# A final gather folded into the expert blocks, blank rows written early, and a post-attention stage normalised on ScalarE

## What was changed

Each row scattered to `sorted_in` is now 516 values wide: the normed row, the doubled residual, alpha, the row's own number and padding. An expert block can so finish its rows: sum and statistics on VectorE, the root on ScalarE, the norm on GpSimd, and one indirect write that puts 128 rows to their places in the output. Blank rows carry a number past the end, which the write's bound drops. `finish` and `sorted_out` are gone. The blank rows are written in the middle of the attention stage. `attention_out` and `experts` are written out by chunk and by block instead of in loops; in `attention_out` ScalarE applies both norms as `scale * x + offset`, VectorE keeps the statistics, three buffers hold the attention's rows, and the weights of the experts are issued one per chunk, once the first three chunks are in.

```diff
# qkv_attention, GpSimd
+                pool.memset(blank[:, 0:2 * DM + 1], 0.0).then_inc(blank_set, 1)
+                pool.memset(blank[:, 2 * DM + 1:ROW], float(PAST)).then_inc(blank_set, 1)
...
+                    if j == NQD // 2:
+                        pool.wait_ge(blank_set, 2)
+                        pool.dma_start(D["sorted_in"].rearrange("(b p) n -> p b n", p=P),
+                                       blank[:].unsqueeze(1).to_broadcast([P, BLOCKS, ROW])).then_inc(blank_out, 16)
# attention_out, GpSimd
-                pool.dma_start(D["sorted_in"].rearrange("(b p) n -> p b n", p=P),
-                               zeros[:].unsqueeze(1).to_broadcast([P, BLOCKS, DM])).then_inc(zero_out, 16)
-                for e in range(E1):
-                    pool.dma_start(keep["w1"][:, e * KD:(e + 1) * KD, :],
-                                   D["w1"][e].rearrange("(k p) n -> p k n", p=P)).then_inc(keep["w1_in"], 16)
+                for r in range(RY):
+                    pool.wait_ge(ya_in[r], 16)
+                load_w1(0)
+                for i in range(NC):
+                    pool.wait_ge(x3_ready, (i + 1) * JT)
+                    pool.tensor_tensor(att[:, i * JT:(i + 1) * JT, DM:2 * DM], x3[i % 2][:], x3[i % 2][:],
+                                       ALU.add).then_inc(kept, 1)
+                    if i + 1 < E1:
+                        load_w1(i + 1)
# attention_out, ScalarE
+                def norm(i):
+                    act.wait_ge(off_ready, i + 1)
...
+                    for j in range(JT):
+                        act.activation(x3[i % 2][:, j, :], s[i % 2][:, j, :], ACT.Identity,
+                                       bias=off[:, i % 2, j:j + 1], scale=rs[:, i % 2, j:j + 1]).then_inc(x3_ready, 1)
+                def norm_again(i):
+                    act.wait_ge(off2_ready, i + 1)
+                    for j in range(JT):
+                        act.activation(att[:, i * JT + j, 0:DM], x3[i % 2][:, j, :], ACT.Identity,
+                                       bias=off2[:, i % 2, j:j + 1],
+                                       scale=rs2[:, i % 2, j:j + 1]).then_inc(input_ready, 1)
...
+                for i in range(NC + 1):
+                    if i + 1 < NC:
+                        take_yT(i + 1)
+                    if i:
+                        take_x3T(i - 1)
+                    if i < NC:
+                        root(i)
+                    if i:
+                        root_again(i - 1)
+                    if i < NC:
+                        norm(i)
+                    if i:
+                        norm_again(i - 1)
+                        take_affinity(i - 1)
# attention_out, VectorE
+                for i in range(NC + 1):
+                    if i < NC:
+                        add(i)
+                    if i:
+                        stats_again(i - 1)
+                    if i < NC:
+                        scale(i)
+                    if i:
+                        scale_again(i - 1)
# experts, GpSimd
+                for i in range(BLOCKS):
+                    pool.wait_ge(x_in[i % NX], 16 * (i // NX + 1))
+                    if i >= NO:
+                        pool.wait_ge(rows_out[i % NO], 16 * (i // NO))
+                    pool.tensor_copy(token[i % NO][:], xb[i % NX][:, 2 * DM + 1:2 * DM + 2]).then_inc(token_ready, 1)
+                    pool.wait_ge(rs_ready, i + 1)
+                    pool.tensor_scalar(o[i % NO], s[i % 2], mv[:, i % 2, 0:1], rs[:, i % 2:i % 2 + 1],
+                                       ALU.subtract, ALU.mult).then_inc(norm_ready, 1)
...
+                    pool.indirect_dma_start(D["out_rows"][:], bass.IndirectOffsetOnAxis(ap=token[i % NO][:, 0:1], axis=0),
+                                            o[i % NO], None, bounds_check=L - 1, oob_is_err=False
+                                            ).then_inc(rows_out[i % NO], 16)
# experts, ScalarE and VectorE, in each block
+                    if i:
+                        spread(i - 1)        # ScalarE: Sqrt of the variance; VectorE: its reciprocal
...
                     nc.vector.tensor_tensor(y[i % 2], p_y[:], b2[:, e, :], ALU.add).then_inc(y_ready, 1)
+                    row_sums(i)              # VectorE: alpha * y + doubled residual, bn_stats, bn_aggr
# build
-            with Mem(nc) as st:
-                finish(nc, st.sem, D, keep)
```

More of the change, by code:

```diff
@@ L1276, in qkv_attention @@
         mask1 = m.sb("s6_mask1", [P, TC])
+        blank = m.sb("s6_blank", [P, ROW])
+        blank_set, blank_out = S("blank_set"), S("blank_out")
         p_1 = [m.ps(f"s6_p_1{i}", [P, TC]) for i in range(R1B)]
@@ L1694, in _ @@
[L1694 to L1703, removed]
+                load_xr(0)
+                load_ya(1)
@@ L1723, in keep_input @@
[L1723 to L1735, removed]
@@ L1736, in _ @@
-                pool.wait_ge(zero_out, 16)
+                for r in range(RY):
+                    pool.wait_ge(ya_in[r], 16)
+                load_w1(0)
+                for i in range(NC):
+                    pool.wait_ge(x3_ready, (i + 1) * JT)
[3 more added lines that the diff above has]
+                        load_w1(i + 1)
@@ L1781, in _ @@
[L1781 to L1792, removed]
+                project(0)
+                for i in range(NC + 1):
+                    if i + 1 < NC:
+                        turn_att(i + 1)
+                    if i:
+                        turn_x3(i - 1)
+                    if i + 1 < NC:
+                        project(i + 1)
+                    if i:
+                        affinity(i - 1)
@@ L1815, in _ @@
[L1815 to L1826, removed]
@@ L1827, in _, with take_affinity, root @@
-                R.scalar_std(act, NC - 2, 1)
-                for n in range(2):
-                    take_x3T(NC - 2, n)
-                    R2.scalar_std(act, NC - 2, n)
-                    take_affinity(NC - 2, n)
+                def take_affinity(i):
+                    act.wait_ge(aff_mm, i + 1)
+                    nc.scalar.copy(aff[:, i * JT:(i + 1) * JT, :], p_a[:]).then_inc(aff_taken, 1)
+                def root(i):
+                    act.wait_ge(mv_ready, (i + 1) * JT)
+                    act.activation(std[:, i % 2, :], mv[:, i % 2, :, 1], ACT.Sqrt,
+                                   bias=eps[:, 0:1]).then_inc(std_ready, 1)
@@ L1868, in _, with add @@
-                add(NC - 2, 1)
-                norm(NC - 2, 0)
-                norm(NC - 2, 1)
-                norm_again(NC - 2, 0)
-                norm_again(NC - 2, 1)
+                def add(i):
+                    dve.wait_ge(xr_in[i % 2], 16 * (i // 2 + 1))
+                    if i >= 2:
+                        dve.wait_ge(x3_ready, (i - 1) * JT)
+                    for half in range(2):
+                        dve.wait_ge(out_ready, 2 * i + half + 1)
+                        nc.vector.tensor_tensor(s[i % 2][:, 2 * half:2 * half + 2, :], p_o[half][:],
+                                                xr[i % 2][:, 2 * half:2 * half + 2, :], ALU.add).then_inc(sum_ready, 1)
+                    if i >= 2:
+                        dve.wait_ge(mv_ready, (i - 1) * JT)
+                    for j in range(JT):
+                        dve.wait_ge(sum_ready, 2 * i + j // 2 + 1)
+                        dve.bn_stats(bst[:, i % 2, j, :], s[i % 2][:, j, :]).then_inc(stat_ready, 1)
+                    if i >= 2:
+                        dve.wait_ge(off_ready, i - 1)
+                    for j in range(JT):
+                        dve.wait_ge(stat_ready, i * JT + j + 1)
+                        dve.bn_aggr(mv[:, i % 2, j, :], bst[:, i % 2, j, :]).then_inc(mv_ready, 1)
@@ new lines, in stats_again @@
+                def stats_again(i):
+                    if i >= 2:
+                        dve.wait_ge(mv2_ready, (i - 1) * JT)
+                    for j in range(JT):
+                        dve.wait_ge(x3_ready, i * JT + j + 1)
+                        dve.bn_stats(bst2[:, i % 2, j, :], x3[i % 2][:, j, :]).then_inc(stat2_ready, 1)
+                    if i >= 2:
+                        dve.wait_ge(off2_ready, i - 1)
+                    for j in range(JT):
+                        dve.wait_ge(stat2_ready, i * JT + j + 1)
+                        dve.bn_aggr(mv2[:, i % 2, j, :], bst2[:, i % 2, j, :]).then_inc(mv2_ready, 1)
@@ L1875, in route @@
+                nc.vector.memset(eps[:], EPS).then_inc(eps_ready, 1)
+                for i in range(NC + 1):
+                    if i < NC:
+                        add(i)
+                    if i:
+                        stats_again(i - 1)
+                    if i < NC:
+                        scale(i)
+                    if i:
+                        scale_again(i - 1)
 def route(nc, S, D, keep):
-    att, aff, alpha, slot, expert_of = (keep[n] for n in ("att", "aff", "alpha", "slot", "expert_of"))
+    att, aff, slot, expert_of = (keep[n] for n in ("att", "aff", "slot", "expert_of"))
@@ L2043, in experts, with expert @@
```

(174 more changed lines are left out.)

356 lines of the change are left out of this document (156 added, 200 removed).

## What the kernel has to compute

```python
x = _layernorm(x + _L0_attn_ref(...))        # state-space scan
x = _layernorm(x + _L0_ffn_ref(...))
x = _layernorm(x + _L1_attn_ref(x, W_Q, W_K, W_V, W_O))   # y @ W_O.T is in the stage changed
x = _layernorm(x + _L1_ffn_ref(x, ...))

def _L1_ffn_ref(x, centroids, ln_g, ln_b, w1, b1, w2, b2):   # 8 experts, 256 -> 1024 -> 256
    aff = x @ centroids.T
    assign = jnp.argmax(aff, axis=1)
    order = jnp.argsort(assign)
    xs, es = x[order], assign[order]
    alpha = sigmoid(aff at the row's own expert)
    for e in range(8):
        h = relu(_layernorm(xs, ln_g[e], ln_b[e]) @ w1[e].T + b1[e])
        ye = xs + h @ w2[e].T + b2[e]
        # rows of expert e take ye
    out_sorted = alpha * y + (1.0 - alpha) * xs
    return out_sorted[inverse of order]
```

## The kernel as it stood

| | before |
|---|---|
| median of 3 runs | 3530.86 us (3530.68 to 3534.15) |
| the profiled execution's own time / its span | 3531.18 us / 3529.3 us |
| TensorE busy over the span | 3072.0 us (87%) |
| VectorE, ScalarE, GpSimd busy | 2637.5, 2030.4, 1047.6 us |
| expert stage: TensorE's L2098, L2116, L2108, L2091 from 2950 us on | 149.0, 145.4, 46.7, 15.4 us |
| VectorE 128x256 in `finish`: sum L2256, statistics L768, norm L785 | 480, 411, 416 ns each |
| VectorE's norms and statistics in `attention_out` (L785, L768) | 13.5 + 11.0 and 11.2 + 11.1 us |
| DMA, 2985 to 3150 us | 32.95 MB, mean 200 GB/s, near 400 GB/s at first |

### One profiled run, no edit

How to read it: one execution, slowest core, us unless ns; L and a number is a source line. 1 busy time by engine, 2 the same in 40 slices (tenths; PEclk the granted TensorE clock), 3 DMA queues, 4 the chain that set the end, 5 groups by cost and what they waited for, 6 DMA issues and landing times. The chain is left out here.

```text
span 3529.3 us, 46714 instructions
## 1 busy us (share of the span) xinstructions
PE 3072.0 (87%) x14616; PEld 1359.4 (39%) x14617; DVE 2637.5 (75%) x4933; ACT 2030.4 (58%) x4064; POOL 1047.6 (30%) x868
## 2 busy tenths in 40 slices
PE   8958888888877798999999999999999997729993
PEld 3324444444446453223233333333332323616662
DVE  6759999999975468988889888988876754613335
ACT  6866776667741144667777777777777765202221
POOL 0019999999971043100010101100000012230003
PEclk9869999999999899999999999999999998769996
DMA  3353434443424154000110001000000003440113
GB/s 146 118 166 92 120 108 111 108 107 92 95 57 155 34 155 114 11 13 7 30 32 13 8 15 44 16 13 7 21 3 3 4 3 115 147 163 31 33 33 104
DMA packets 176449, 233.40 MB, mean 66 GB/s; under 512 B 34946, under 2 KB 112004, under 8 KB 175860
## 3 DMA queue, kind: packets, MB, share of 16 engines
q1 hardware_dynamic: 169732, 208.97, 21.1%
q0 software_dynamic: 6512, 21.89, 1.7%
HBM read 156.76 MB, written 73.66 MB: 65 GB/s over the span
## 5 line engine op out<-in xcount | busy, mean ns | idle before, releaser
L1558 ACT ACTIVATE xt<-s_p 128x512 f32<-128x512 f32 (+3 forms) x2304 | 1115.1, 582 | 483.9 <-PE s_p L1454 482.3
L1580 DVE TENSOR_REDUCE s_mx<-s_p 128x1 f32<-128x512 f32 x1792 | 1096.2, 679 | 169.8 <-PE s_p L1443 169.4
L1443 PE MATMUL s_p<-s_ks,s_qs 96*128 96x512 bf16 (+3 forms) x2304 | 822.7, 366 | 36.6 <-DVE s_mx L1580 28.4
L1454 PE MATMUL s_p<-s_qs,s_ks 99*128 99x512 bf16 (+3 forms) x2304 | 820.9, 365 | 20.4 <-ACT xt L1558 11.0
L694 PE MATMUL s_p_y<-s_hC,ident 128*128 128x512 f32 x1024 | 550.6, 656 | 127.5 <-POOL s_hC L532 127.4
L532 POOL TENSOR_TENSOR s_hC<-s_h,s_rep_c 128x2048 f32<-128x2048 f32 x128 | 579.0, 4531 | 78.3 <-DVE s_h L648 61.4
L1409 POOL TENSOR_SCALAR_AFFINE_SELECT xt<-xt 128x128 f32<-128x128 f32 x512 | 150.2, 293 | 1446.8 <-ACT xt L1558 1421.1
L1473 PE MATMUL s_p_oT<-xt,s_v 128*17 128x512 f32 (+3 forms) x4608 | 516.9, 565 | 0.0
L1443 PEld LDWEIGHTS s_p<-s_ks,s_qs 96*128 96x128 bf16 x2304 | 223.1, 97 | 528.0 <-DVE s_mx L1580 301.2
L648 DVE TENSOR_TENSOR_SCAN s_h<-s_dA,s_state,s_p_op 128x512 f32<-128x512 f32 x256 | 326.3, 1279 | 47.2 <-PE s_p_op L681 30.3
L1454 PEld LDWEIGHTS s_p<-s_qs,s_ks 99*128 99x128 bf16 x2304 | 222.2, 97 | 343.5 <-ACT xt L1558 233.7
(11 more groups left out here) (225 smaller groups left out, 2933.4 us busy)
## 6 DMA issues: line engine op xcount, KB each, us to landing
s_rep_c<-bc SPq DMA_DIRECT2D x32, 1024.0 KB, 9.2
s_rep_b<-bc SPq DMA_DIRECT2D x16, 1024.0 KB, 8.3
qk<-s_ks SPq DMA_DIRECT2D x66, 128.0 KB
sz<-s_sz SPq DMA_DIRECT2D x32, 256.0 KB, 2.4
u<-s_u SPq DMA_DIRECT2D x32, 256.0 KB, 2.4
delta<-s_delta SPq DMA_DIRECT2D x32, 256.0 KB, 2.0
s_delta<-delta SPq DMA_DIRECT2D x32, 256.0 KB, 3.0
s_u<-u SPq DMA_DIRECT2D x32, 256.0 KB, 3.5
```

Of the source, the lines that this page charges most:

```text
L1443: mm = nc.tensor.matmul(p[:, 0:w], qs[0:SR, q_slot(ph), hh * TC + i * P:hh * TC + (i + 1) * P], ks[0:SR, k_slot(G, kc), hh * TC:hh * TC + ...
L1454: nc.tensor.matmul(p_2[k % R2B][:, off:TC], ks[0:SR + 3, k_slot(G, g), hh * TC + x * P:hh * TC + (x + 1) * P], qs[0:SR + 3, q_slot(ph), hh ...
L1558: nc.scalar.activation(pt[j % RPQ][:, hh, off:TC], p_2[k % R2B][:, off:TC], ACT.Exp, scale=DH ** -0.5).then_inc(exp_ready, 1)
L1580: nc.vector.reduce_max(mx[:, ph % 2, hh * 4 + i, kc:kc + 1], p_1[n % R1B][:, 0:w], AXX).then_inc(s1_taken, 1)
```

## On the chip

The kernel now needs 2.5% less time.

| | before | after |
|---|---|---|
| median of 4 runs | 3530.77 us (3529.62 to 3534.15) | 3441.2 us (3438.48 to 3443.62) |
| ratio, 95% interval | | 0.9745 (0.9728 to 0.9761) |
| span of the profiled execution | 3529.3 us | 3436.8 us |

The kernel became 89.6 us faster by the medians, 92.5 us by the two profiled spans. The spans can be cut at TensorE's own events: its last matmul of the attention, the matmul that ranks the rows in `route`, its first transposition of an expert block, its last matmul of the last block, and the end.

The account below looks back on a forecast made before the run. Behind the attention each stage was taken to have its own limit, the last being a tail with TensorE standing still. Tail, stage behind the attention and wider rows: 3531 - 48 - 20 + 3 = 3466 us, range 3452 to 3488.

Parts of the forecast that it names:

- The tail, minus 48 us: Last stage, 57 us of gather, add and normalise behind TensorE's end, moves into the expert blocks: minus 48 us.
- The chain behind the last block: After the last expert block: one sum, statistics, root, GpSimd's product, one indirect write and its landing, about 9 us.
- The extra work fits under TensorE: Expert stage: TensorE busy 99.95 us of 100, VectorE 37.45; some 1.3 us more per block on VectorE fit in.
- The feared change of ScalarE's tables between Sqrt and Relu: Expert stage, with VectorE and GpSimd's writes: blocks go from 8.3 to 10.2 us, 74 us back, near 3540 us; slower 0.05.
- The expert blocks stay as they are, at 8.3 us: Expert stage: 39 blocks in about 325 us, 8.3 us each, with the last stage's work folded in.
- The stage behind the attention, minus 20 us: Stage from about 2974 to 3092 us: both waits nearly go and the clock stays high, minus 20 us.
- with fewer gaps the clock stays high: Stage behind the attention: fewer gaps keep the clock high; included in the minus 20 us, without a size of its own.
- The waits in that stage: Stage behind the attention: TensorE's 11.8 us for the attention's rows and 11.4 us for VectorE's first normalisation nearly go.
- The chain at the end: End of the stage behind the attention: a longer chain, included in the minus 20 us without its own size.
- Which part of the rebuilding did it: Stage behind the attention: blank rows moved, weights delayed, and 64 normalisations on ScalarE together remove both waits; no separate sizes.
- The wider rows, plus 3 us: Scatter before the expert blocks: rows twice as wide add 4.2 MB, which beside the weights fill the queues; plus 3 us.

## Afterwards

### Why the prediction was right and wrong

It said faster, and gave 3466 us with a range of 3452 to 3488; measured were 3441.2 us. The direction held, the size did not: the kernel fell 11 us below the range.

The main cause of the kernel's 89.6 us is twofold. A tail of 57.0 us, in which TensorE stood still while rows were gathered, added and normalised, became 10.4 us, because the same work now runs under the matmuls of 39 expert blocks. And the stage behind the attention went from 121.4 to 84.6 us, with 24.2 us less of TensorE's waits and 13.1 us less of the same matmuls, which ran at a higher granted clock. With that stage put back as it was, the kernel still took only 3475.8 us beside 3526.5 for the kernel before: some 50 us for the fold and the expert loop, the rest for the stage.

Point by point:

- **The tail, minus 48 us.** Right: minus 46.6. The chain behind the last block was taken as 9 us and was 10.4; GpSimd's product of 128x256 took 1.22 us and its indirect write 1.08 us to issue.
- **The extra work fits under TensorE.** Right. TensorE was busy 99.94 us of 100 in the expert stage with VectorE at 51.13 and GpSimd at 34.15. The feared change of ScalarE's tables between Sqrt and Relu did not happen: the expert stage has 39 Sqrt between its Relus and one table load of 1283 ns. By the Trainium skill, "ScalarE: Activation LUTs", section "Table sets: the hidden batching unit", cheap functions such as Relu, Copy and Identity are in every set; the single load agrees with that.
- **The expert blocks stay as they are, at 8.3 us.** Missed by a little: the stage was read as about 325 us and was 328.8, 8.4 us a block, and it did not stay but fell to 323.3. The old kernel with its loops written out and nothing else changed had 324.1 us in this stage: three blocks take 23.95 us instead of 24.47, so nearly all of the 5.5 us went with the loop.
- **The stage behind the attention, minus 20 us.** This is the step that failed: measured minus 36.7. The term that was mis-sized is the clock. The forecast named two waits of TensorE, 11.8 us for rows of the attention and 11.4 us for VectorE's norm, 23.2 us together; it took 20 us for the stage, the other 3 left for what would stay and for a longer chain at the end, and so put nothing at all for "with fewer gaps the clock stays high". The same matmuls took 81.5 us before and 68.4 after: 13.1 us. Before, the granted clock was 0.65 to 0.89 in the stretches of 10 us from 2990 to 3080, a mix of 0.50 and 1.00, that is of 1.2 and 2.4 GHz; after each wait of over 3 us 8 transpositions took 1.94 to 1.97 us, and 1.07 in the three places where TensorE had worked without a wait since the product with `w_o` before them. After, the clock was 1.00 from 2980 to 3030, and with the blank rows and weights issued first again in the new kernel the clock fell between the waits and the matmuls grew back to 76.2 us. The Trainium skill, "TensorE: Matmul & The Clock Gate", section "What's actually happening", says that the throttled state is the default and that activity releases it; the rows of before and after agree.
- **The waits in that stage.** Nearly right in sum, and in part by luck. The 11.8 us for rows of the attention were read from a list that began at 2985 us, inside the stage, and left out the first wait, of 11.83 us, which ended at 2980.28. The whole was 23.6 us, and 7.9 were left after: 15.7 less. The norm's 11.4 us went. But TensorE then waited 2.9 us more for ScalarE's copies of the transposed rows. Together the waits fell by 24.2 us where 23.2 had been named: the two errors nearly cancelled. The chain at the end did not grow either: from the last product with `w_o` to the ranks it took 21.6 us before and 18.6 after.
- **Which part of the rebuilding did it.** The prediction gave both the queues and ScalarE's norms. In the new stage the queues' order was the larger: with blank rows and weights issued first again it took 107.8 us instead of 84.6, with the norms on VectorE again 96.9, with both 113.6. But in the old stage the queues' order alone brought only 8.2 us, as the wait for VectorE's norm rose from 11.4 to 19.9 us when the wait for the rows fell. Neither part gave the whole gain alone.
- **The wider rows, plus 3 us.** About right: plus 1.8. The issue of the 32 writes took 0.3 us of it, 975 ns a write against 964; where the rest comes from stays open.
- **The rest.** 5.5 us of the 92.5 between the two traces lie ahead of the stage, 3.6 of them in front of the attention, where nothing was changed. Of the 25 us between the forecast and the measured median, 17 are the stage behind the attention, 5.5 the expert blocks, and the rest is within what the runs of one kernel spread.

### What to carry to other kernels

Where TensorE alternates between work and waits, price the gaps twice, once as waits and once as slower matmuls behind them: here 24 us of waits came with 13 us of clock. But look at each wait, not only at the sum. With the norms back on VectorE the waits rose by 11.8 us, mostly in pieces of 2.3 us or less, and the matmuls stayed at 68.5 us (16 products follow each wait of 2.3 us, and took 3.7 us twice and 5.4 once); with the old order on the queues the stage had waits of 3.8 to 5.0 us in its middle, the 16 products behind each of those of 3.8 to 4.1 us took 5.4 to 6.2 us, and the matmuls grew to 76.2 us. Read a stage's waits from a window that begins where the stage begins: here the first load was the longest wait, and a window set inside the stage dropped just that. A stage of work that only VectorE and GpSimd do can move under a later or earlier stage bound by TensorE, if one item's chain is short; what it then costs is that chain, once, at the end.

### What the runs showed that was not expected

- A VectorE operation on 128x4 elements with two SBUF inputs took 1.88 us instead of 0.16 when it started 0.03 us after GpSimd's addition on 128x1024, and ended with it. That was so in 7 of 8 chunks of the new kernel with only its two norms moved back to VectorE (1877 to 1881 ns), and in 7 of 8 when the queues' order was put back too (1867 to 1871 ns). In the kernel after, where it falls at another moment, all 8 took 161 to 164 ns. The Trainium skill, "SBUF — State Buffer", section "SBUF: two separate sides", describes a pair of ports that VectorE and GpSimd share as an exclusive lock, which a VectorE operation with two SBUF inputs also needs while GpSimd reads SBUF; the rows agree, down to the end of the hold.
- A hardware loop around expert blocks in which TensorE is busy 99.95 us of 100 was not free: three blocks took 24.47 us in it and 23.95 written out.
- GpSimd took 1.22 us for a product on 128x256 with two per-row operands, and 1.88 us for an addition on four times as many elements.
- Writing 10.3 MB of blank rows in the middle of the attention left no mark on its length: from its first matmul to its last it took 1694 us before and 1692 after.
